# Embedding bags and an MLP: another order of TensorE's work in every second half, 255 columns in place of 258, and moved copies

### Which function is being tuned?

```python
def reference(r_idx, emb, W0, b0, W1, b1, W2, b2):      # r_idx: (512, 16, 20)
    pooled = jax.vmap(lambda w, i: w[i].mean(axis=1), in_axes=(0, 1), out_axes=1)(emb, r_idx)
    cat = pooled.reshape(512, -1)                        # (512, 16 * 64)
    h = jax.nn.relu(cat @ W0 + b0)                       # 512 wide
    h = jax.nn.relu(h @ W1 + b1)                         # 256 wide
    return (h @ W2 + b2)[:, 0]
```

### What was edited?

In the second half of a table (`hb == 1`) all seven lo sums run first, then the three bursts of counts with hi/mid 0 to 2, 3 and 4, 5 and 6 after them. `piece_used` is now signalled at the end of a piece's hi/mid sums. The first half keeps its order. The second half leaves out its first word, so it has 85 words, 255 columns, and the overlap of the two halves falls from 4 samples to 1. Of the nine copies of a half's counts, VectorE makes that of step 7 in place of that of step 1. The load of W0 waits for four of the last second half's seven pieces, not for all, and the first layer waits for the dense part of W0 (1.5 MB in two transfers) at its start and for the gathered part (0.5 MB) only ahead of the gathered tables.

```diff
--- before.py
+++ after.py
@@ -56,7 +56,10 @@
     YP = Y + Y % 2
     X = 2 * Y
     BH = F * X
+
+    FROM = (0, 1)
     HALF_AT = (0, B - BH)
+    assert BH >= HALF_AT[1] + F * FROM[1]
     SHARED = 64 * 2 * F
     BS = 5
     FIRST = 6
@@ -67,7 +70,7 @@
     XN = 2 * YN
     BANKS = 3
 
-    KEEPS = ((0, 2, 3, 4, 5, 6, 7, 8), (1,))
+    KEEPS = ((0, 1, 2, 3, 4, 5, 6, 8), (7,))
     FIRST_KEEPS = ((0, 2, 3, 5, 6, 8), (1, 4, 7))
 
     PIECE_CUTS = tuple(slice(i * PC * D // 4, (i + 1) * PC * D // 4) for i in range(4))
@@ -106,7 +109,8 @@
         return YN if isinstance(t, int) and (t, hb) == (TD - 1, 0) else Y
 
     def words_of(t, hb):
-        return 2 * ys_of(t, hb) if ys_of(t, hb) < Y else X
+
+        return 2 * ys_of(t, hb) if ys_of(t, hb) < Y else X - FROM[hb]
 
     def steps_of(t, hb):
         return -(-ys_of(t, hb) // BS)
@@ -183,7 +187,7 @@
         late = counts[1 - (NH - 1) % 2][:].rearrange("p h x -> p (h x)").bitcast(F32)
         w0_dense = late[:, 0:TU * H0].rearrange("p (t n) -> p t n", n=H0)
         w0_gathered = late[:, TU * H0:(TU + C) * H0].rearrange("p (c n) -> p c n", n=H0)
-        assert (TU + C) * H0 <= X * CH
+        assert NH == 2 * TD - 1 and (TU + C) * H0 <= X * 4 * PC
         hidden = hi_mid[:].rearrange("p k c a d -> p (k c a d)").bitcast(F32)
         h0 = hidden[:, 0:M0 * B].rearrange("p (m b) -> p m b", b=B)
         h1 = hidden[:, M0 * B:(M0 + M1) * B].rearrange("p (m b) -> p m b", b=B)
@@ -255,7 +259,8 @@
         half_kept = sem("half_kept")
         pe_gate = sem("pe_gate")
         weights_landed = sem("weights_landed")
-        w0_landed = sem("w0_landed")
+        w0_dense_landed = sem("w0_dense_landed")
+        w0_gathered_landed = sem("w0_gathered_landed")
         h0_summed = sem("h0_summed")
         h0_ready = sem("h0_ready")
         h1_summed = sem("h1_summed")
@@ -308,14 +313,13 @@
                 for k in range(NP):
                     load_piece(t, k)
 
-            if NH % 2:
-                sp.wait_ge(piece_used, NP * TD)
-            else:
-                sp.wait_ge(half_summed, TD)
+
+
+            sp.wait_ge(piece_used, NP * (TD - 1) + 4)
             for a in range(2):
                 sp.dma_start(w0_dense[a * D:(a + 1) * D, :, :],
-                             W0[a * TU * D:(a + 1) * TU * D].rearrange("(t p) n -> p t n", p=D)).then_inc(w0_landed, 16)
-            sp.dma_start(w0_gathered, W0[TD * D:T * D].rearrange("(c p) n -> p c n", p=P)).then_inc(w0_landed, 16)
+                             W0[a * TU * D:(a + 1) * TU * D].rearrange("(t p) n -> p t n", p=D)).then_inc(w0_dense_landed, 16)
+            sp.dma_start(w0_gathered, W0[TD * D:T * D].rearrange("(c p) n -> p c n", p=P)).then_inc(w0_gathered_landed, 16)
             sp.wait_ge(y_ready, 1)
             sp.dma_start(out.rearrange("(a n) -> a n", a=1), y[:]).then_inc(out_landed, 16)
             sp.wait_ge(out_landed, 16)
@@ -477,7 +481,7 @@
                 if hb == 1:
 
                     dve.wait_ge(half_kept, 2 * t + hb + 2)
-                at = (t - TU * upper) * B + HALF_AT[hb]
+                at = (t - TU * upper) * B + HALF_AT[hb] + F * FROM[hb]
                 where = slice(D * upper, D * upper + D)
                 bh = F * words_of(t, hb)
                 dst = dense_sum[where, at:at + bh]
@@ -819,9 +823,12 @@
                         pe.wait_ge(mid_made, NP * t + k + 1)
                         pe.sem_inc(pe_gate, 1)
                     for c in range(PC):
-                        nc.tensor.matmul(ps_sum[hb][:, 0:F * words_of(t, hb)], hi_mid[:, k, c, :, :].rearrange("p a d -> p (a d)"),
-                                         count_bytes[hb][:, k * PC + c, 0:F, 0:words_of(t, hb)],
-                                         start=(k == 0 and c == 0), stop=False)
+                        last = nc.tensor.matmul(ps_sum[hb][:, 0:F * words_of(t, hb)], hi_mid[:, k, c, :, :].rearrange("p a d -> p (a d)"),
+                                         count_bytes[hb][:, k * PC + c, 0:F, FROM[hb]:FROM[hb] + words_of(t, hb)],
+                                         start=(hb == 0 and k == 0 and c == 0),
+                                                stop=(hb == 1 and k == NP - 1 and c == PC - 1))
+                    if hb == 1:
+                        last.then_inc(piece_used, 1)
 
                 def sum_lo(k):
                     if hb == 0:
@@ -830,11 +837,9 @@
                     for c in range(PC):
                         odd = c % 2
                         last = nc.tensor.matmul(ps_sum[hb][odd * D:(odd + 1) * D, 0:F * words_of(t, hb)], lo[:, k, c * D:(c + 1) * D],
-                                                count_bytes[hb][:, k * PC + c, 0:F, 0:words_of(t, hb)],
-                                                start=False, stop=(k == NP - 1 and c >= PC - 2))
-                    if hb == 1:
-                        last.then_inc(piece_used, 1)
-                    elif k == NP - 1:
+                                                count_bytes[hb][:, k * PC + c, 0:F, FROM[hb]:FROM[hb] + words_of(t, hb)],
+                                                start=(hb == 1 and k == 0 and c < 2), stop=(hb == 0 and k == NP - 1 and c >= PC - 2))
+                    if hb == 0 and k == NP - 1:
                         last.then_inc(half_summed, 1)
 
                 if isinstance(t, int) and t == 0 and hb == 0:
@@ -856,6 +861,19 @@
                         sum_hi_mid(k)
                     for k in (5, 6):
                         sum_lo(k)
+                elif hb == 1:
+
+                    for k in range(NP):
+                        sum_lo(k)
+                    count_burst(0)
+                    for k in (0, 1, 2):
+                        sum_hi_mid(k)
+                    count_burst(1)
+                    for k in (3, 4):
+                        sum_hi_mid(k)
+                    count_burst(2)
+                    for k in (5, 6):
+                        sum_hi_mid(k)
                 else:
                     for k in range(4):
                         sum_hi_mid(k)
@@ -917,7 +935,7 @@
 
             for c in range(C):
                 turn_bags(c)
-            pe.wait_ge(w0_landed, 16 * 3)
+            pe.wait_ge(w0_dense_landed, 16 * 2)
             for m in range(M0):
                 for t in range(TU - 1):
                     first_layer(m, w0_dense[:, t, :], dense_bags(t), t == 0, False)
@@ -927,6 +945,7 @@
                 for m in range(M0):
                     first_layer(m, w0_gathered[:, c, :], gathered_sum[:, c, :], False, False)
 
+            pe.wait_ge(w0_gathered_landed, 16)
             gathered_tables(0)
             if XB > 0:
                 turn_split_bags()
```

### Where does the old version spend its time?

One profiled execution on the slowest core, in us unless ns is written; L12 is line 12 of the kernel. 1 busy time (PEld: TensorE's weight loads), 2 busy tenths in 40 slices (PEclk: granted clock), 3 DMA queues, 4 the chain that ended last, 5 costly groups with the idle time before them and its releaser, 6 DMA issues.

```text
span 537.5 us, 16522 instructions
## 1 busy us (share of the span) xinstructions
PE 506.1 (94%) x6574; PEld 402.8 (75%) x6574; DVE 445.8 (83%) x1069; ACT 408.2 (76%) x412; POOL 382.0 (71%) x396
## 2 busy tenths in 40 slices
PE   2689999999999999999999999999999999996998
PEld 1467888878878888878878878878878878885442
DVE  7997998999999997999997999997999997797100
ACT  6786987998798798798798798798698798771003
POOL 6777777777777777777777777777777777777300
PEclk9989999999999999999999999999999999998899
DMA  8334424424334334333334243243243153176000
GB/s 212 95 96 129 130 63 129 123 67 130 95 95 132 95 95 131 93 95 127 86 103 129 66 121 129 58 130 127 55 134 121 37 157 104 52 202 146 13 0 1
DMA packets 29101, 55.14 MB, mean 103 GB/s; under 512 B 9923, under 2 KB 11203, under 8 KB 29060
## 3 DMA queue, kind: packets, MB, share of 16 engines
q1 hardware_dynamic: 16500, 42.05, 25.5%
q0 software_dynamic: 12160, 12.48, 10.3%
q10 hardware_dynamic: 400, 0.06, 0.1%
HBM read 54.55 MB, written 0.00 MB: 102 GB/s over the span
## 4 chain that ended last, share of the span: by engine, by line
PE 86%; DVE 6%; DMA 3%; issue 2%; ACT 2%; SPq 0%; ACTq 0%; DVEq 0%
PE ps_sum L822 46%; PE ps_sum L832 23%; PE ps_count L785 9%; PE ps_count L913 6%; DMA counts<-in_L_rec_W 3%; DVE rest L415 2%; ACT counts L644 1%; PE ps_sum L945 1%; DVE lo L421 1%; DVE onehot_q L427 1%; DVE onehot_h L427 1%; DMA idx_y<-in_r_idx 1%; DVE counts L464 0%; PE ps_count L951 0%; PE ps_sum L756 0%
## 5 line engine op out<-in xcount | busy, mean ns | idle before, releaser
L348 POOL DMA_INDIRECT rows<-in_L_rec_emb,idx_rows x380 | 374.6, 986 | 115.7 <-issue 115.5
L822 PE MATMUL ps_sum<-counts,hi_mid 128*128 128x258 fp8e3 (+1 forms) x2254 | 273.3, 279 | 10.8 <-issue 5.0
L822 PEld LDWEIGHTS ps_sum<-counts,hi_mid 128*128 128x128 bf16 x2254 | 213.1, 97 | 65.4 <-issue 16.8
L644 ACT ACTIVATE counts<-ps_count 128x980 int32<-128x980 f32 (+2 forms) x172 | 152.6, 959 | 33.6 <-PE ps_count L785 33.0
L832 PE MATMUL ps_sum<-counts,lo 128*64 128x258 fp8e3 (+1 forms) x2254 | 139.8, 278 | 0.0
L832 PEld LDWEIGHTS ps_sum<-counts,lo 128*64 128x64 bf16 x2254 | 122.2, 108 | 8.9 <-issue 1.1
L421 DVE TENSOR_TENSOR lo<-rest 128x224 bf16<-128x224 f32 x336 | 108.9, 385 | 2.9
L415 DVE TENSOR_TENSOR rest<-values 128x224 f32<-128x224 f32 x336 | 109.9, 387 | 0.4
L627 ACT ACTIVATE hi_mid<-rest 128x896 bf16<-128x896 bf16 x84 | 80.4, 957 | 31.4 <-DVE rest L415 31.3
L617 ACT ACTIVATE onehot_h<-onehot_h,worth 128x4312 bf16<-128x4312 bf16 x22 | 86.0, 3907 | 12.3 <-DVE onehot_h L427 12.3
L624 ACT ACTIVATE hi_mid<-values 128x896 bf16<-128x896 bf16 x84 | 79.8, 950 | 0.3
(11 more groups left out here) (45 smaller groups left out, 77.5 us busy)
## 6 DMA issues: line engine op xcount, KB each, us to landing
values<-in_L_rec_emb SPq DMA_DIRECT2D x84, 448.0 KB, 3.5
rows<-in_L_rec_emb,idx_rows POOLq DMA_INDIRECT x380
counts<-in_L_rec_W SPq DMA_DIRECT2D x2, 768.0 KB
idx_y<-in_r_idx SPq DMA_DIRECT2D x2, 300.0 KB, 5.7
w<-in_L_rec_W SPq DMA_DIRECT2D x1, 512.0 KB
counts<-in_L_rec_W SPq DMA_DIRECT2D x1, 512.0 KB
idx_in<-in_r_idx SPq DMA_DIRECT2D x1, 200.0 KB, 5.0
idx_y<-in_r_idx ACTq DMA_DIRECT2D x1, 60.0 KB, 2.4
```

The costliest lines, as they stand in the source:

```text
L348: nc.gpsimd.indirect_dma_start(rows[:, g % SLOTS, j, :], None, emb_rows, bass.IndirectOffsetOnAxis(ap=idx_rows[:, t - TG0, n, j:j + 1].bit ...
L644: nc.scalar.activation(dst, src, ACT.Copy).then_inc(kept[0], 1)
L822: nc.tensor.matmul(ps_sum[hb][:, 0:F * words_of(t, hb)], hi_mid[:, k, c, :, :].rearrange("p a d -> p (a d)"), count_bytes[hb][:, k * PC + ...
```

### What were the times without the change?

| | us |
|---|---|
| median of 3 runs (533.76 to 534.11) | 534.06 |
| the profiled execution, its own time | 539.29 |
| its span in the profile | 537.5 |
| TensorE matmul busy in the span | 506.1 (94%) |
| VectorE busy | 445.8 (83%) |
| ScalarE busy | 408.2 (76%) |
| GpSimd busy | 382.0 (71%) |
| hi/mid sums (L822), 2254 matmuls | 273.3 |
| lo sums (L832), 2254 matmuls | 139.8 |
| counts (L785), 1936 matmuls | 59.1 |
| first layer (L913), 48 matmuls | 23.6 |

### What was predicted before the run?

The prediction took TensorE to bound the kernel, by the length of its matmuls and short waits where halves begin. It summed 2.1 + 3.5 + 1.5 - 1.1 - 0.5 = 5.5 us off 534.06, so 528.6 us, between 525.3 and 532.3.

### Did it help?

About level: a run takes 0.25% less time than it did.

| | us |
|---|---|
| before, median of 20 runs (533.76 to 537.55) | 534.48 |
| after, median of 20 runs (533.01 to 533.75) | 533.37 |
| ratio after to before | 0.9975, 95% interval [0.9967, 0.9982] |
| the profiled execution after, its own time | 533.48 |
| its span | 531.7 |

The change took 1.1 us off, where the forecast took 5.5 us off and set 525.3 us as the low end and 532.3 us as the high end. The two profiled spans differ by 5.8 us, the medians by 1.1 us: the profiled execution of before, at 539.29 us, was 4.8 us above the median of 534.48, and this turns out to matter. TensorE matmul is busy for 504.3 us (before 506.1), VectorE 444.7 (445.8), ScalarE 406.9 (408.2), GpSimd 383.5 (382.0).

The account below looks back on a forecast made before the run.

Parts of the forecast that it names:

- the columns: Hi/mid matmuls and lo pairs of 11 second halves: three columns fewer save 1.3 ns a matmul, 2.1 us in all.
- W0's wait: Ahead of the first layer: TensorE's 3.75 us idle shrinks with three quarters of the bytes awaited and earlier issue, 3.5 us won.
- the waits at the starts of halves: At 22 starts of halves, behind ScalarE's last copies: one copy on VectorE takes back 0.15 us each, 1.5 us as likely.
- a third copy on ScalarE: First burst of counts: ScalarE makes all three copies, reaches later ones late; 0.1 us lost in each of 11 first halves, 1.1 us.
- the early tables: In the early tables, where VectorE is late anyway, the change may lose 0.5 us.

### Why was the prediction wrong?

The measured gain is 1.1 us (534.48 to 533.37, ratio 0.9975). The prediction forecast 5.5 us, as the sum of five terms: 2.1 us for the columns, 3.5 for W0's wait, 1.5 for the waits at the starts of halves, less 1.1 for a third copy on ScalarE and less 0.5 in the early tables. The first two were far too large, by 5.1 us together, which more than covers the miss of 4.4 us. The other three were forecast at 0.1 us lost together and came out some 0.6 us won, but as the difference of amounts several times as large as forecast, so it is luck that this part of the sum came near. (Each table is summed in two halves. For a half TensorE sums the hi/mid and the lo parts, and between these sums it makes the counts of the next half in three bursts of three steps, which ScalarE and VectorE copy.)

**W0: forecast 3.5 us, measured 0.5.** The prediction took TensorE's 3.75 us wait for W0, the weights of the first layer, from the one profiled execution, and gave nearly all of it to the change. With the old load put back into the changed kernel it took 533.84 us, against 533.37. The wait of 3.75 us was peculiar to that execution, which at 539.29 us stood 4.8 us above the median: the same kernel profiled again waited 0.91 us, and three near variants with the same load 1.0, 0.8 and 0.6 us. The page showed the warning, a profiled time of 539.29 us beside a median of 534.06, and the prediction didn't ask which rows held those 5 us. They were this wait and what came behind it: the granted clock stood at 0.50 for the next 5 us, against 1.00 behind the 0.91 us wait, and the 40 first-layer matmuls took 19.97 us against 17.43. By the Trainium skill, "TensorE: Matmul & The Clock Gate", section "What's actually happening", TensorE falls back to 1.2 GHz when idle and gets 2.4 GHz when busy; the trace agrees, with 0.50 behind the idle of 3.75 us and 1.00 later on, while the idle of 0.91 us left the clock at 1.00.

**Columns: forecast 2.1 us, measured none.** The slope of 0.43 ns a column came from matmuls of 132 and 258 columns, and was used for a step of three. The kernel before with 255 columns alone took 534.62 us against 534.54, and 42 hi/mid matmuls took 5.10 us against 5.09. With 252 columns they took 4.92 us; with 255 from the first word on, 5.09 us again. So in this layout, three bytes of 32-bit words read with a stride, 85 words cost what 86 do and 84 cost 4.0 ns a matmul less. The lo sums didn't get shorter even at 84 words (3.45 us for 56 against 3.42 to 3.44). The Trainium skill, "TensorE: Matmul & The Clock Gate", section "Back-to-back issue gap", has the isolated gap of a warm matmul grow by 1/2.4 ns a column. That agrees with the slope of 0.43 ns between 132 and 258 columns, and not with the step from 258 to 255, where the measurement decides.

**The waits at the starts of halves: forecast 1.5 us won, and more was won.** This mechanism was right. From the first half of table 3 to that of table 11, which are eight tables, the waits ahead of first halves (0.45 to 0.53 us each) and second halves (0.15 to 0.20 us) add up to 4.6 us before and 0.9 us after; those of second halves are gone, and up to 0.2 us is left ahead of a first half.

**The price of ScalarE's third copy: forecast 0.1 us a first half, measured about 0.9.** VectorE's copy of step 1 of a half's nine count steps went to ScalarE, and ScalarE's of step 7 to VectorE. The prediction saw that ScalarE would make all three copies of the first burst of counts in a row and be late, but looked for the stall at the third burst. That this burst began 0.02 us behind the copies in the profile of before was no wait: it began 5.09 us after the 42 hi/mid sums ahead of it, which take that long in every half. Most of the stall came at the second: step 5 needs the banks of step 2, the third copy ended at 326.05 us, and step 5 started at 326.11. The second burst took 1.54 us in place of 0.79, and the third 0.83 in place of 0.71. In the eight tables the bursts of counts took 6.9 us more than before. With VectorE copying step 1 again and all else as changed, the kernel took 531.61 us, 1.8 us less; the second burst was back at 0.80 us, and the starts of first halves waited 0.3 us.

**The early tables: forecast 0.5 us lost, and 2.4 us were won.** The first half of table 3 starts at 148.78 us after the change and at 151.21 us before, where the old order waited up to 1.50 us for copies:

```profile
151.21 6.80 PE L822 MATMUL ps_sum<-counts,hi_mid 128*128 128x258 fp8e3 x56 [1.50 <-ACT counts L644]
```

With VectorE copying step 1 again it starts at 150.26 us. So here the exchange of copies is worth 1.5 us of the 2.4, while in the eight tables behind it costs 3.3 us (329.0 us against 325.7): by these profiles, one of each kernel, VectorE is the better place for step 7 early on, and for step 1 later. A kernel that does both was not run. The second burst of tables 1 and 2 is 0.28 us longer than before, and not 0.74.

**Where the time went, start to end.** Typical profiles of before (534.09 us) and after (533.48 us) compare so. Up to the first half of table 3, 2.4 us are won. From there to the first half of table 11 it is 327.2 us before (to 478.44) and 329.0 after (to 477.76): 1.7 us lost. The bursts of counts take 6.9 us more (42.7 against 35.8), and the sums with the waits ahead of them 5.2 us less (286.3 against 291.4); 3.7 of these are the waits at the starts of halves. From there to the first layer it is 14.1 and 14.3 us, and the rest is the same within 0.1 us.

So the main cause of the small gain is that the change's two sure-looking savings are nearly empty (columns 0, W0 0.5 us), while the exchange of copies turned part of TensorE's waits at the starts of halves (3.2 us in the eight tables with the old copies, 0.9 us with the new ones) into a wait inside the second burst, which costs more (the bursts take 42.7 us in place of 35.8). That exchange costs 1.8 us of what the rest of the change wins: without it the kernel is 2.9 us faster than before (531.61 us against 534.54). What stays open is the idle 1.0 to 1.6 us inside the last lo sums, which the new order has (0.3 us with step 1 back) and the old order doesn't. It eats what W0's earlier load could give: from the start of the last half to the first layer the changed kernel takes 14.3 us, and a typical execution before 14.1. The profile names no releaser. A 16 KB packet of an instruction queue lands 1.3 to 1.5 us before TensorE goes on, in all three profiles that have this idle, which makes a wait for instructions likely, but no run tested it.

### What carries over to other kernels?

When a profiled execution is 1% above the median, find out first which rows hold the difference, and price nothing by them until a second profile shows them again. For a small change of a size, measure that very size: a slope between two far sizes says little about three columns. When copies move from one engine to another, follow each buffer to the step that takes it next, here three steps later, and not only to the end of the stage. And look at the stages one by one: the same exchange won 1.5 us in the early tables and cost 3.3 us in the later ones.

### What did the runs show of the hardware?

- hi/mid matmuls of 3 x 86, 3 x 85 and 3 x 84 strided fp8 elements: 42 in 5.09, 5.09 to 5.10 and 4.92 us. The lo matmuls, 64 rows wide and in pairs, took 3.42 to 3.44, 3.44 and 3.45 us for 56.
- The first layer started 14.0 us after W0's issue in one execution of the kernel before and 16.8 us in another. Behind the longer wait the granted clock was 0.50 for 5 us: 2.8 us more of waiting went with 5.4 us in all.
- An idle of 0.91 us ahead of the first layer left the granted clock at 1.00.
- In the three profiles of kernels with the new order TensorE idled for 0.3 to 1.6 us ahead of a matmul that waits for no semaphore, and a 16 KB packet of an instruction queue had landed 1.3 to 1.5 us before that matmul. That the one causes the other isn't shown.
